# Identity products in the first groups' waits, a split of the moments, and selection products over 128 rows

## What was changed

TensorE multiplies the identity by itself into bank 7 (128 columns) at places of its program around the first groups: seven times among the scores ahead of group 0, eight times in group 0, twice each in groups 1, 2, 7 and 11; nothing reads these products. The moments of half two's tiles (layernorm statistics) come as two tiles in group 0 and two in group 1, where all four came in group 0; ScalarE scales all four tiles in group 2, and TensorE turns them together in group 3, where groups 2 and 3 had two each. The selection reads all 128 rows of queries and keys with one matrix for each g, zero outside the group's rows, where it read the 32 rows of the group; the matrices are four times as large in the load, and cast in four pieces.

```diff
@@ -31,6 +31,7 @@
 GROUPS = G * BATCH
 QUAD = 32
 SHIFT_ROW = 24
+WARMED = (0, 1, 2, 2 * G - 1, 3 * G - 1)
 TURNED_AT = (2 * G - 1, 3 * G - 1, 3 * G + 2)
 WARM_UP = 4
 EPS = 1e-5
@@ -79,8 +80,8 @@
         w12 = sb("w12", [P, E, 2, 2 * HID], r32)
         wq = sb("wq", [P, P])
         wk = sb("wk", [P, P])
-        picks = sb("picks", [P, 4, P])
-        pick = sb("pick", [P, 4, P], r32)
+        picks = sb("picks", [P, G, 4 * P])
+        pick = sb("pick", [P, G, 4 * P], r32)
         wv = sb("wv", [P, P])
         wo = sb("wo", [P, P])
         bo = sb("bo", [P, P])
@@ -458,8 +459,8 @@
 
             def act_group(m):
                 b, g = m // G, m % G
-                if m in (2, 3):
-                    third_turned(TPB * g, TPB, 7, m - 1)
+                if m == 3:
+                    third_turned(TPH, TPH, 7, 1)
                 if m == G:
                     queries_hi(1)
                 if m in TURNED_AT:
@@ -470,8 +471,8 @@
                     o_copy(m - 1, 0 if m == GROUPS - 1 else 7)
                 if m + 3 < GROUPS:
                     stacked(m + 3)
-                if m in (1, 2):
-                    for t in range(TPB * (g + 1), TPB * (g + 2)):
+                if m == 2:
+                    for t in range(*HALVES[1]):
                         third_scaled(t)
 
 
@@ -485,8 +486,8 @@
                 gates(n, n == 0)
                 if n == 2:
                     act.copy(kx[:, 0, :], ctxT[:, :]).then_inc(S["k_hi"], 1)
-                if n == 3:
-                    act.copy(pick[:, :, :], picks[:, :, :]).then_inc(S["pick_s"], 1)
+                if 3 <= n < 3 + G:
+                    act.copy(pick[:, n - 3, :], picks[:, n - 3, :]).then_inc(S["pick_s"], 1)
                 if n == 0:
                     normed_hi(1)
                     logits_out(0)
@@ -769,8 +770,8 @@
                 ins.then_inc(S["y_w"], 1)
 
 
-            def sum_moments(h):
-                moments(3, HALVES[h], lambda t: dve.wait_ge(S["y_w"], E * (h + 1)))
+            def sum_moments(span):
+                moments(3, span, lambda t: dve.wait_ge(S["y_w"], E * (t // TPH + 1)))
 
             def queries_lo(h):
                 cols = slice(h * HALF, (h + 1) * HALF)
@@ -833,8 +834,8 @@
                     normalise(b - 1, 1)
                 if more:
                     maxima(m + 1, 2)
-                if m == 0:
-                    sum_moments(1)
+                if m in (0, 1):
+                    sum_moments((TPH + TPB * m, TPH + TPB * (m + 1)))
                 if b == BATCH - 1 and g == 1:
                     normalise(b - 1, 1)
                 if more:
@@ -857,7 +858,7 @@
                 if n >= 2:
                     weigh(n - 2)
                 if n == E + 1:
-                    sum_moments(0)
+                    sum_moments(HALVES[0])
             weigh(UNITS - 2)
             dve.wait_ge(S["setup"], 1)
             maxima(0, 0, 1)
@@ -1112,7 +1113,7 @@
 
 
             def project_queries(h):
-                pe.wait_ge(S["x3T_s"], 1 + 2 * h)
+                pe.wait_ge(S["x3T_s"], h + 1)
                 ins = pe.matmul(bk[7][:, :], wq[:, :], x3T[:, h * HALF:(h + 1) * HALF], start=True, stop=True)
                 ins.then_inc(S["q_ps"], 1)
 
@@ -1120,11 +1121,11 @@
                 b, g = m // G, m % G
                 pe.wait_ge(S["q_lo"], b // 2 + 1)
                 pe.wait_ge(S["stack_s"], m)
-                cols, rows = slice(b * SEQ, (b + 1) * SEQ), slice(g * QUAD, (g + 1) * QUAD)
+                cols = slice(b * SEQ, (b + 1) * SEQ)
                 for a, x in enumerate((qx, kx)):
                     for n in range(2):
-                        ins = pe.matmul(bk[bank][:, a * SEQ:(a + 1) * SEQ], pick[rows, 2 * a + n, :], x[rows, n, cols],
-                                        start=n == 0, stop=n == 1, tile_position=(g * QUAD, 0))
+                        ins = pe.matmul(bk[bank][:, a * SEQ:(a + 1) * SEQ], pick[:, g, (2 * a + n) * P:(2 * a + n + 1) * P],
+                                        x[:, n, cols], start=n == 0, stop=n == 1)
                 ins.then_inc(S["pick_ps"], 1)
 
 
@@ -1204,11 +1205,10 @@
                 b, g = m // G, m % G
                 if m >= 2:
                     pe.wait_ge(S["o_ev"], m - 1)
-                if m in (2, 3):
-                    for t in range(TPB):
-                        pe.wait_ge(S["ln3"], TPB * g + t + 1)
-                        ins = pe.transpose(bk[7][:, t * P:(t + 1) * P], xn[:, TPB * g + t, :], ident)
-                    ins.then_inc(S["x3T_ps"], 1)
+                if m == 3:
+                    turn("ln3", "x3T_ps", 7, 1)
+                if m in WARMED:
+                    keep_warm(7, 2)
                 if m == G:
                     project_queries(1)
                 if g == 0 and b >= 2:
@@ -1226,8 +1226,8 @@
 
             def bank7_free(m):
                 b, g = m // G, m % G
-                if m in (2, 3):
-                    pe.wait_ge(S["x3T_s"], m)
+                if m == 3:
+                    pe.wait_ge(S["x3T_s"], 2)
                 if m == G:
                     pe.wait_ge(S["q_lo"], 2)
                 if g == 0 and b >= 2:
@@ -1255,7 +1255,11 @@
                     outputs(m - 1, 0)
                 if more:
                     scores(m + 1, 2)
+                    if m == 0:
+                        keep_warm(7, 2)
                     scores(m + 1, 3)
+                if m == 0:
+                    keep_warm(7, 4)
                 if m >= 1 and not final:
                     bank7_free(m)
                     outputs(m - 1)
@@ -1278,7 +1282,7 @@
                     pe.wait_ge(S["route_s"], 18)
                     project_queries(0)
                 if n == UNITS - 2:
-                    pe.wait_ge(S["pick_s"], 1)
+                    pe.wait_ge(S["pick_s"], G)
                     pe.wait_ge(S["k_lo"], 1)
                 if n >= UNITS - 2:
                     pick_group(n - UNITS + 2, 7)
@@ -1296,8 +1300,11 @@
                 scores(0, r)
             down(UNITS - 1)
             pick_group(2)
-            for r in range(2, 4):
-                scores(0, r)
+            scores(0, 2)
+            pe.wait_ge(S["stack_s"], 2)
+            keep_warm(7, 4)
+            scores(0, 3)
+            keep_warm(7, 3)
             scores(1, 0)
             pe.wait_ge(S["setup"], 1)
             for m in range(GROUPS):
@@ -1350,11 +1357,11 @@
         return np.ascontiguousarray(v.reshape(NT, P, P).transpose(1, 0, 2))
 
 
-    picks = np.zeros((P, 4, HPG, 4, HD), np.float32)
+    picks = np.zeros((P, G, 4, HPG, 4, HD), np.float32)
     for n, copies in enumerate(((0, 2), (1,), (0, 1), (2,))):
         for p in range(P):
             for c in copies:
-                picks[p, n, p // HD % HPG, c, p % HD] = 1.0
+                picks[p, p // QUAD, n, p // HD % HPG, c, p % HD] = 1.0
     const = np.zeros((P, N_CONST), np.float32)
     row = np.arange(P) % QUAD
     const[:, C_ONE] = row == SHIFT_ROW
@@ -1372,7 +1379,7 @@
         "w12": np.ascontiguousarray(np.concatenate([a["L0_ffn_W1"], a["L0_ffn_W2"]], axis=2).transpose(1, 0, 2)),
         "w3": np.ascontiguousarray(a["L0_ffn_W3"].reshape(E, HB, P, P).transpose(2, 0, 1, 3).reshape(P, E, HB * P)),
         "wq": a["L1_xattn_W_q"], "wk": a["L1_xattn_W_k"], "wv": a["L1_xattn_W_v"], "wo": a["L1_xattn_W_o"],
-        "bo": rows(a["L1_xattn_b_o"]), "sel": picks.reshape(P, 4, P), "fk": a["L1_ffn_kernel"], "fb": rows(a["L1_ffn_bias"]),
+        "bo": rows(a["L1_xattn_b_o"]), "sel": picks.reshape(P, G, 4 * P), "fk": a["L1_ffn_kernel"], "fb": rows(a["L1_ffn_bias"]),
     }
     nc = bacc.Bacc("TRN2", target_bir_lowering=False, num_devices=1)
     args = [nc.dram_tensor(f"in_{k}", v.shape, mybir.dt.from_np(v.dtype), kind="ExternalInput").ap()
```

## What the kernel has to compute

```python
x = x + _L0_xattn_ref(_layernorm(x), ctx, ...)   # bidirectional attention, then one linear layer
x = x + _L0_ffn_ref(_layernorm(x), Wg, W1, W2, W3)   # 8 experts, each computed for all tokens, top-2 weights
x = x + _L1_xattn_ref(_layernorm(x), ctx, W_q, W_k, W_v, W_o, b_o)   # 16 heads of 8 features
x = x + _L1_ffn_ref(_layernorm(x), ...)   # one 128x128 product of values rounded to fp8
```

```python
Q = (decoder_input @ W_q).reshape(B, Sd, HEADS, HEAD_DIM)
K = (encoder_output @ W_k).reshape(B, Se, HEADS, HEAD_DIM)
V = (encoder_output @ W_v).reshape(B, Se, HEADS, HEAD_DIM)
scores = jnp.einsum('bqhd,bkhd->bhqk', Q, K) / jnp.sqrt(jnp.float32(HEAD_DIM))
attn = jax.nn.softmax(scores, axis=-1)
out = jnp.einsum('bhqk,bkhd->bqhd', attn, V).reshape(B, Sd, E)
return out @ W_o + b_o
```

## The kernel as it stood

| | before |
|---|---|
| median of 3 runs | 222.67 us (221.23 to 223.35) |
| the profiled execution, its own time | 221.37 us |
| its span in the trace | 219.6 us |
| TensorE matmul busy | 190.6 us, 87% |
| TensorE weight load busy | 144.5 us, 66% |
| VectorE busy | 141.1 us, 64% |
| ScalarE busy | 104.2 us, 47% |
| TensorE's share of the chain that ended last | 73% |
| VectorE's share of it | 13% |

### Its profile

One profiled execution on the slowest core, in us unless ns is written; L12 is line 12 of the kernel. 1 busy time (PEld: TensorE's weight loads), 2 busy tenths in 40 slices (PEclk: granted clock), 3 DMA queues, 4 the chain that ended last, 5 costly groups with the idle time before them and its releaser, 6 DMA issues.

```text
span 219.6 us, 3790 instructions
## 1 busy us (share of the span) xinstructions
PE 190.6 (87%) x1340; PEld 144.5 (66%) x1340; DVE 141.1 (64%) x404; ACT 104.2 (47%) x185; POOL 36.8 (17%) x52
## 2 busy tenths in 40 slices
PE   5698999999999999989997799899998997789322
PEld 4486797788888988867896555556665665445110
DVE  3899567675575557545449854457758776555684
ACT  2276575554232223433341465657557766346333
POOL 3715264613000003000000320200000000004400
PEclk9879999999999999999999656769969999556955
DMA  6991000000000000000000000000000000000002
GB/s 223 392 395 56 3 0 1 0 3 0 0 4 0 0 0 3 0 0 0 3 0 1 0 3 0 0 3 0 1 3 0 3 1 3 0 0 4 0 0 96
DMA packets 3330, 6.61 MB, mean 30 GB/s; under 512 B 880, under 2 KB 2160, under 8 KB 3056
## 3 DMA queue, kind: packets, MB, share of 16 engines
q1 hardware_dynamic: 1440, 5.51, 6.4%
q10 hardware_dynamic: 1872, 0.87, 1.4%
HBM read 5.84 MB, written 0.52 MB: 29 GB/s over the span
## 4 chain that ended last, share of the span: by engine, by line
PE 73%; DVE 13%; issue 6%; ACT 4%; DMA 1%; POOL 1%; DVEq 0%; ACTq 0%; POOLq 0%
PE banks L1109 12%; PE bank L1176 10%; PE bank L1143 9%; PE bank L932 5%; PE bank L934 5%; PE bank L933 5%; DVE negm L788 5%; PE bank L1151 2%; PE banks L1163 2%; PE banks L932 2%; PE banks L934 2%; PE banks L933 2%; PE bank L1185 2%; DMA xs<-in_x 1%; PE bank L1198 1%
## 5 line engine op out<-in xcount | busy, mean ns | idle before, releaser
L788 DVE TENSOR_REDUCE negm<-bank 128x2 f32<-128x512 f32 x64 | 42.7, 688 | 24.9 <-PE bank L1143 24.6
L445 ACT ACTIVATE raw<-banks 128x1024 f32<-128x1024 f32 x32 | 31.0, 1021 | 22.6 <-PE banks L1163 22.6
L1143 PE MATMUL bank<-stk 32*128 32x256 f32 x128 | 32.8, 353 | 5.4 <-DVE negm L788 4.7
L408 ACT ACTIVATE att<-bank 128x512 f32<-128x512 f32 x32 | 19.1, 598 | 38.5 <-PE bank L934 25.6
L1143 PEld LDWEIGHTS bank<-stk 32*128 32x128 f32 x128 | 22.0, 218 | 20.1 <-issue 16.2
L1176 PE MATMUL bank<-raw,vones 128*32 128x256 f32 x256 | 23.3, 494 | 1.1 <-DVE ao L807 1.0
L767 DVE SCALAR_TENSOR_TENSOR xs<-banks,rw,xs 128x128 f32<-128x128 f32 x64 | 18.0, 344 | 6.0 <-PE banks L1109 5.8
L1109 PEld LDWEIGHTS banks<-raw,attT 128*128 128x128 f32 x176 | 21.3, 191 | 0.9
L1109 PE MATMUL banks<-raw,attT 128*128 128x128 f32 x176 | 21.5, 275 | 0.0
L932 PE MATMUL bank<-xT,w 128*128 128x512 f32 x48 | 20.5, 428 | 0.0
L934 PE MATMUL bank<-xT,w 128*128 128x512 f32 x48 | 18.8, 392 | 0.0
(11 more groups left out here) (194 smaller groups left out, 340.7 us busy)
## 6 DMA issues: line engine op xcount, KB each, us to landing
raw<-in_w SPq DMA_DIRECT2D x1, 2048.0 KB, 10.4
raw<-in_w SPq DMA_DIRECT2D x1, 1024.0 KB, 9.8
xs<-in_x SPq DMA_DIRECT2D x2, 256.0 KB, 3.2
ctxT<-in_ctxT SPq DMA_DIRECT2D x1, 512.0 KB, 4.7
ctx<-in_ctx SPq DMA_DIRECT2D x1, 512.0 KB, 5.7
wl<-in_wl SPq DMA_DIRECT2D x1, 256.0 KB, 6.7
picks<-in_sel ACTq DMA_DIRECT2D x1, 256.0 KB, 11.5
out<-cT SPq DMA_DIRECT2D x1, 256.0 KB, 2.1
```

Source lines behind the costliest of these rows:

```text
L408: act.activation(silus[:, k, :], bk[2 * k][:, :], ACT.Silu).then_inc(S["silu_s"], 1)
L445: act.activation(probs[:, m % 2, 2 * r:2 * r + 2, :, :].rearrange("p h k q -> p (h k q)"), pair[r][:, :], ACT.Exp, scale=ATT_SCALE).then_i ...
L788: dve.tensor_reduce(negm[:, m % 2, :, c0:c0 + 1].rearrange("p t c -> p (t c)"), bk[score_bank(m, r)][:, :].rearrange("p (t k) -> p t k", t ...
L1143: ins = pe.matmul(bk[score_bank(m, r)][:, t * SEQ:(t + 1) * SEQ], stk[rows, m % G, t * P:(t + 1) * P], stk[rows, m % G, SEQ:2 * SEQ], star ...
```

## On the chip

The kernel now needs 1.9% more time.

The changed kernel is slower: 225.17 us median of ten executions (222.94 to 230.43), against 221.54 (219.02 to 229.08) for the kernel before; the ratio is 1.0191, 95% interval 1.0126 to 1.0255. Medians are over all executions, ratios leave out those that were disturbed. The profiled execution took 223.07 us, with a span of 221.3 us.

A forecast was written before the change was run, and what follows sets the result against it. It took TensorE's fall to half clock, between the expert layers' end and the fourth attention group, as the price to win back. 4.5 - 1.7 + 1.0 - 0.5 = 3.3 us gain gave 219.4 us, range 215.5 to 223.5.

The forecast's parts named there:

- The failed step: In the attention groups, selection products over 128 rows overlap less with their 32-row neighbours, costing 0.5 us in all.
- the forecast's other terms: Gain of 4.5 us from the held clock, 1.7 us cost of identity products, about 1 us saved in group 7.
- The clock: From group 1's maxima to group 5's, the clock stays up; 4.5 us of the 7.8 us excess comes back.
- 1.7 of their own cost: Identity products on the path: 1.0 us for the 15 by group 0's end, 0.7 for the four later pairs.
- Group 3's wait: In group 3 the wait for ScalarE's scaled tiles stays at 0.8 us and grows by 0.9.
- the slower case: Group 3's unfilled wait or the 32-row products let the clock fall: about 225.5 us; chance of slower 0.16.
- The load: The four-fold selection load and the extra casts lie under other work.
- The later pair in group 7: Identity products in group 7 may save about 1 us in that group's own dip of the clock.

## Afterwards

### Why the prediction was wrong

**The main cause.** The change is slower, 225.17 us against 221.54, since the selection over all 128 rows stands on a ring of waits through ScalarE and lengthens the attention's groups. With the selection alone put back to 32 rows the kernel took 216.79 us, 1.9% less than the kernel before (ratio 0.9814); with the wide selection kept but moved behind the shifted scores, 219.05 us. In the profiled executions the way from group 0 to group 13 takes 61.91 us with the wide selection, 56.79 with the narrow one: 5.1 us. Of these, 3.9 us lie between group 3 and group 13 (47.87 against 43.99 us), and moving the wide selection brings them all back (43.93). The other 1.2 us lie in groups 0 to 2 (14.04 against 12.80 us) and do not come back (14.15): there TensorE, with the identity products, is busy 3.94 of 4 us (126 to 130 us) in either place, and the products' own time counts. The spans of the two kernels differ by 6.0 us (221.3 and 215.3), their medians by 8.4; what the medians have beyond the spans no trace shows, and the wait of group 3, below, may be a part of it.

**The failed step: "selection products over 128 rows overlap less with their 32-row neighbours, 0.5 us in all".** The direction was seen, and the size was off by ten; the forecast's other terms alone give 218.9 us. A product over 32 rows starts 0.01 us beside one of another row group; one over 128 rows stands alone, so that scores, selection and shifted scores come one after the other, and the exponentials start 1.64 us after the scores, not 1.11 (1.22 in the kernel with the selection put back). I counted the lost overlap on TensorE, and left out who waits behind it: moved behind the shifted scores, the same products leave the group at 4.17 us. From group 3 on, what counts is the delay of ScalarE. The exponentials, the copy of the heads, the next product for the bank that the copy frees, and the next scores follow one another, and that ring had little room in a group of 4.14 us; 0.53 us more of it made 4.48. This comes back in every group up to the last selection. The Trainium skill states in "TensorE: Matmul & The Clock Gate", Part 3 on packing small matmuls, that products in distinct row groups run at the same time; the starts 0.01 us apart agree.

**The clock: right.** I expected the identity products to fill TensorE's idle time before group 1 and so to hold the full clock, for 4.5 us less 1.7 of their own cost. With the narrow selection on both sides they bring group 0 to 5 from 28.85 to 23.23 us, 5.6 us, and delay group 0 by 1.2 us: 4.4 us net, where 2.8 were forecast. One of them takes 0.27 us at full clock (four take 1.09), not the 0.19 that I took from a transpose; by group 1's addition the 15 early ones have delayed it by 1.7 us (127.65 against 125.93), where 1.0 was counted. With the wide selection, too, the clock of the profiled execution was 1.00 where it had been 0.50, and the mean rose from 0.88 to 0.943. A higher mean clock did not make a shorter kernel. Nor were the full rows needed for it: with the selection over 32 rows the clock was 1.00 from 118 to 170 us.

**Group 3's wait: the slower case, half right.** I had named the longer, unfilled wait for the scaled tiles, with the clock falling after it, as the way to about 225.5 us. I priced the wait at 1.7 us; it is 1.30 us before the first transpose, and the four transposes then take 1.38 us, as each waits for its tile, where four were priced at 0.75. That the time came near 225.5 us is luck, for the longer groups are the larger part of it. Filled with six identity products, that wait let the kernel take 222.57 us instead of 225.17: its ten executions lie between 220.65 and 223.56 us, where of twelve of the changed kernel eleven lie between 222.94 and 226.13. So some 2.6 us hang on that wait. That the slower executions of the changed kernel lose the clock there is not shown, since its one trace kept it; a run with the matrices loaded once shows it falling to 0.50 at 142 to 150 us, and taking 15.24 us from group 3 to 5 instead of 11.32. The mean clocks do not decide it either: the traced execution with the wait filled has 0.928, though it kept the clock after group 3, and took 223.56 us; that of the changed kernel has 0.943 and took 223.07. Even with the wait filled, the change only comes level with the kernel before (ratio 1.0016). The longer groups have taken the rest.

**The load: hidden as said, nearly.** I put the fourfold load under other work. With the selection's matrices loaded once, a quarter of the load, the expert unit near 92 us came 0.5 us earlier and group 0 0.45 us earlier; its time, 227.22 us, is not lower, but in its trace the clock was lost after group 3. Of the 1.5 us between the traces of before and after at that unit, 0.75 are the first four score products of the first attention, which took 2.05 us in the changed kernel and in the one with everything of the selection put back, and 1.30 in the trace of the kernel before. It is the same code, so that part is not the load; by these durations more of it ran at half clock.

**The later pair in group 7: a cost, not a gain.** I credited it with 1 us for the dip of the clock at 158 to 166 us. The dip is also absent in the two runs without any added identity product, so the pair is not what removed it; what did stays open. With the wide selection that group takes 4.75 us with the pair (157.40 to 162.15) and 4.26 without it (161.75 to 166.01).

### What to carry to other kernels

Before a small product is widened, ask what runs beside it and who waits behind it: here the 32-row products overlapped with their neighbours, and full-height ones in the same place held back the engine that waited for the products after them, by 0.53 us a group. If it has to be wide, put it behind what the ring needs; that helps where TensorE has idle time left, and did not in the three groups that the identity products had filled. When one change holds the clock and another makes the loop longer, read a group at the same granted clock before and after (here 4.14 and 4.48 us); the mean clock hides it.

### What the runs showed of the hardware

- Four 32-row products cost more than four over 128 rows where their neighbours are 128 rows high. Between the experts' 128-row products the narrow selection takes 0.64 us and the next product 0.33 (102.84, 103.48, 103.81 us in the kernel before); the wide one takes 0.55 and the next 0.23 (104.30, 104.85, 105.08). There the wide selection is the cheaper one by 0.19 us; between the attention's 32-row products it is the dearer one.
- After nearly the same wait in group 3 the clock fell in one trace and not in another of nearly the same program (with the selection's matrices loaded once 1.29 us, TensorE busy 2.71 of 4 us at 134 to 138, clock 0.50 at 142 to 150; in the changed kernel 1.30 us, busy 2.87, clock 1.00). The fall made the way from group 3 to 5 3.9 us longer (15.24 against 11.32).
- The clock that the records show and the durations need not agree: in the changed kernel's trace the first four score products of the first attention take 2.05 us at a recorded clock of 1.00, and 2.04 us where group 3's wait is filled, at a recorded clock of 0.50; the same products take 1.30 us in the trace of the kernel before, where the clock is recorded to fall from 1.00 to 0.50 at 10 us. So a mean clock that differs by 0.015 need not mean another time.
